# Two re-orderings in a decoder kernel: the quadrants of apply in the first cross attention, and the place of the small products in the second

## The edit

In the first cross attention the second sequence of a pair has its heads' halves swapped between the two banks of scores and in V, so that the four products of one column block in apply go from both row halves to both column halves. Apply signals once at its end and writes one bank a sequence, not one bank for half the heads; project waits for both copies. In the second, the small products move to even tiles, for all engines behind the peak and ahead of the projection, and the two applies of an odd tile follow each other.

```diff
--- before.py
+++ after.py
@@ -543,7 +543,7 @@
...
-            applied, c_cp = signal("applied", 32), signal("c_cp", 32)
+            applied, c_cp = signal("applied", 16), signal("c_cp", 32)
...
                 for b in range(2):
                     w.wait_ge(*free[V_BANK + b])
                     for r in range(2):
-                        m = e.matmul(ps[64 * r:64 * r + 56, V_BANK + b, :], ck[:, 2 * t + b, :], wr[:, r],
+                        m = e.matmul(ps[64 * r:64 * r + 56, V_BANK + b, :], ck[:, 2 * t + b, :], wr[:, r ^ b],
                                      start=True, stop=True)
                     m.then_inc(v_mm.sem, 1)
...
                             for r in range(2):
                                 rows = slice(64 * r, 64 * r + 64)
-                                m = e.matmul(ps[64 * b:64 * b + 56, r, 56 * c:56 * c + 56], qT[rows, i, c % 4, n:n + 56],
+                                m = e.matmul(ps[64 * b:64 * b + 56, r ^ b, 56 * c:56 * c + 56], qT[rows, i, c % 4, n:n + 56],
                                              kT[rows, i, c % 4, n:n + 56], start=False, stop=True, skip_group_check=True)
                     m.then_inc(scored.sem, 1)
@@ -640,23 +640,24 @@
 
                 def apply(t):
                     w.wait_ge(*v_cp(2 * t + 2))
-                    for g in range(2):
-                        w.wait_ge(*free[C_BANK + g])
-                        w.wait_ge(*p_cp(2 * t + g + 1))
-                        for c in range(4 * g, 4 * g + 4):
-                            for b in range(2):
-                                for r in range(2):
-                                    n = 128 * (c % 4) + 64 * b
-                                    m = e.matmul(ps[64 * r:64 * r + 64, C_BANK + g, n:n + 64],
-                                                 V[64 * r:64 * r + 56, t % 2, b, 64 * c:64 * c + 64],
-                                                 PT[64 * r:64 * r + 56, c, 64 * b:64 * b + 64], start=True, stop=True)
-                        m.then_inc(applied.sem, 1)
-                        free[C_BANK + g] = c_cp(2 * t + g + 1)
+                    for b in range(2):
+                        w.wait_ge(*free[C_BANK + b])
+                    for c in range(8):
+                        w.wait_ge(*p_cp(2 * t + c // 4 + 1))
+                        for b in range(2):
+                            for r in range(2):
+                                o = 64 * (r ^ b)
+                                m = e.matmul(ps[o:o + 64, C_BANK + b, 64 * c:64 * c + 64],
+                                             V[64 * r:64 * r + 56, t % 2, b, 64 * c:64 * c + 64],
+                                             PT[64 * r:64 * r + 56, c, 64 * b:64 * b + 64], start=True, stop=True)
+                    m.then_inc(applied.sem, 1)
+                    for b in range(2):
+                        free[C_BANK + b] = c_cp(2 * t + b + 1)
 
                 def project(t):
                     w.wait_ge(*free[O_BANK])
                     for c in range(8):
-                        w.wait_ge(*c_cp(2 * t + c // 4 + 1))
+                        w.wait_ge(*c_cp(2 * t + 2))
                         m = e.matmul(ps[:, O_BANK, 0:128], CT[:, c, :], wo[:, c, :], start=(c == 0), stop=(c == 7))
                     m.then_inc(projected.sem, 1)
                     free[O_BANK] = joined(t + 1)
...
                 if t >= 2:
-                    w.wait_ge(*applied(2 * t - 2))
+                    w.wait_ge(*applied(t - 1))
...
                             if t >= 2:
-                                w.wait_ge(*applied(2 * t - 2))
+                                w.wait_ge(*applied(t - 1))
...
                     early(e, w, t, "exped")
                     if 1 <= t <= NT:
-                        for g in range(2):
+                        for b in range(2):
                             if t >= 2:
                                 w.wait_ge(*projected(t - 1))
-                            w.wait_ge(*applied(2 * t - 1 + g))
-                            e.copy(CT[:, 4 * g:4 * g + 4, :], ps[:, C_BANK + g, :].rearrange("p (c n) -> p c n", c=4)) \
+                            w.wait_ge(*applied(t))
+                            e.copy(CT[:, :, 64 * b:64 * b + 64], ps[:, C_BANK + b, :].rearrange("p (c n) -> p c n", c=8)) \
                                 .then_inc(c_cp.sem, 1)
...
                 if b + 1 < B:
-                    f[9].append(("full", b + 1))
+                    f[10].append(("full", b + 1))
...
-                    f[11].append(("turn", b - 1))
+                    f[4].append(("fold", b - 1))
+                    f[6].append(("turn", b - 1))
                 if b >= 3 and b % 2:
-                    for kt, step in ((1, "out"), (3, "norm"), (6, "scale"), (7, "finish")):
+                    for kt, step in ((0, "out"), (3, "norm"), (6, "scale"), (8, "finish")):
                         f[kt].append((step, (b - 3) // 2))
                 if b == 2:
-                    f[3].append(("query", 3))
+                    f[2].append(("query", 3))
...
                 for n in range(B * NK + 2):
                     b, kt = divmod(n, NK)
+                    steps = side(b)[kt] if n < B * NK else []
+                    small = [x for x in steps if x[0] in ("full", "fold", "turn", "out", "finish", "query")]
+                    singles = [x for x in steps if x[0] in ("keys", "values")]
                     if n < B * NK:
                         yield ("score", b, kt)
                         if kt < 6 and b + 1 < B:
                             yield ("peak", b + 1, 6 + kt)
                         if kt >= 6 and b + 2 < B:
                             yield ("peak", b + 2, kt - 6)
-                    steps = side(b)[kt] if n < B * NK else []
-                    short = [x for x in steps if kt % 2 and x[0] in ("full", "fold", "turn", "out", "finish", "query")]
+                        yield from small
                     if n >= 3 and n % 2:
                         yield ("apply", *divmod(n - 3, NK))
-                        yield from short
                         yield ("apply", *divmod(n - 2, NK))
-                    singles = [x for x in steps if x[0] in ("keys", "values")]
                     yield from singles
-                    yield from [x for x in steps if x not in short and x not in singles]
+                    yield from [x for x in steps if x not in small and x not in singles]
```

More of the change, by code:

```diff
@@ L1733, in side @@
                 if b >= 1:
-                    f[5].append(("fold", b - 1))
-                    f[11].append(("turn", b - 1))
+                    f[4].append(("fold", b - 1))
+                    f[6].append(("turn", b - 1))
                 if b >= 3 and b % 2:
-                    for kt, step in ((1, "out"), (3, "norm"), (6, "scale"), (7, "finish")):
+                    for kt, step in ((0, "out"), (3, "norm"), (6, "scale"), (8, "finish")):
                         f[kt].append((step, (b - 3) // 2))
                 if b == 2:
-                    f[3].append(("query", 3))
+                    f[2].append(("query", 3))
                 if b and b + 2 < B:
```

## What the kernel has to compute

```python
# layer 0: 16 heads of 64; the causal mask leaves the first 56 context rows
q = (query @ Wq + bq).reshape(B, T, H, Dk)
k = (key @ Wk + bk).reshape(B, S, H, Dk)
v = (value @ Wv + bv).reshape(B, S, H, Dv)
q = q * (1.0 / jnp.sqrt(jnp.asarray(Dk, q.dtype)))
scores = jnp.einsum('bthd,bshd->bhts', q, k)
causal = jnp.tril(jnp.ones((T, S), scores.dtype))
attn = jax.nn.softmax(scores + NEG_INF * (1.0 - causal), axis=-1)
out = jnp.einsum('bhts,bshd->bthd', attn, v).reshape(B, T, H * Dv) @ Wo + bo
...
# layer 1: 16 heads of 8, rotary, over all 1500 context rows
q = _rope((x_query @ Wq.T).reshape(B, T_q, h, d).transpose(0, 2, 1, 3), T_q)
k = _rope((x_kv @ Wk.T).reshape(B, T_k, h, d).transpose(0, 2, 1, 3), T_k)
v = (x_kv @ Wv.T).reshape(B, T_k, h, d).transpose(0, 2, 1, 3)
attn = jax.nn.softmax(jnp.einsum('bhqd,bhkd->bhqk', q, k) * SCALE, axis=-1)
out = jnp.einsum('bhqk,bhkd->bhqd', attn, v).transpose(0, 2, 1, 3).reshape(B, T_q, DIM) @ Wo.T
```

## Where the time went without the edit

| | |
|---|---|
| measured time | 1364.77 us |
| profiled execution, its time / span | 1372.08 / 1370.2 us |
| busy over the span: TensorE, VectorE, ScalarE, GpSimd | 1251.2, 1063.5, 799.3, 837.6 us |
| 180 to 210 us (first cross attention), TensorE / VectorE / ScalarE | 30.00 / 24.07 / 12.99 us |
| 800 to 1000 us (second cross attention), TensorE / VectorE / ScalarE | 197.69 / 177.02 / 164.03 us |
| peak reduction (L2127), 384 of them | 454.4 us, 1195 ns each |
| scores of the first cross attention (L626), 1024 matmuls | 17.6 us |
| one "full" product (L2019), from its start to that of the apply behind it | 0.31 us (904.09 to 904.40) |
| granted TensorE clock, 800 to 1200 us | 1.00 |

### Its profile

How to read it: one execution, slowest core, us unless ns; L and a number is a source line. 1 busy time by engine, 2 the same in 40 slices (tenths; PEclk the granted TensorE clock), 3 DMA queues, 4 the chain that set the end, 5 groups by cost and what they waited for, 6 DMA issues and landing times.

```text
span 1370.2 us, 41872 instructions
## 1 busy us (share of the span) xinstructions
PE 1251.2 (91%) x17134; PEld 868.9 (63%) x17134; DVE 1063.5 (78%) x1817; ACT 799.3 (58%) x1760; POOL 837.6 (61%) x839
## 2 busy tenths in 40 slices
PE   6877999998897899668989999999999999987998
PEld 4546777878894666425556556566656656555976
DVE  6796686765676888687878988988988987885556
ACT  2442335336563333137768888888888887877441
POOL 6674332161566666468758778778777877765033
PEclk9887999999999899979999999999999999999999
DMA  5000900004521503284675656656756665545112
GB/s 142 1 2 1 286 33 2 2 27 122 167 62 32 87 1 79 80 162 125 142 155 116 152 133 115 156 130 123 152 137 131 132 142 101 134 108 164 34 48 55
DMA packets 84847, 136.15 MB, mean 99 GB/s; under 512 B 19809, under 2 KB 68322, under 8 KB 81314
## 3 DMA queue, kind: packets, MB, share of 16 engines
q1 hardware_dynamic: 80946, 125.87, 39.8%
q0 software_dynamic: 3712, 7.61, 1.9%
HBM read 98.38 MB, written 40.76 MB: 102 GB/s over the span
## 4 chain that ended last, share of the span: by engine, by line
PE 48%; DVE 3%; ACT 3%; issue 2%; DMA 1%; POOL 1%; SPq 0%; ACTq 0%; DVEq 0%; POOLq 0%
PE ps L2050 12%; PE ps L2034 8%; PE ps L1987 7%; PE ps L1996 6%; PE ps L2010 5%; ACT ARENA L2206 2%; PE ps L2512 2%; PE ps L2476 2%; DVE ARENA L2127 2%; PE ps L2523 1%; PE ps L2059 1%; PE ps L2486 1%; PE ps L2019 1%; DMA ARENA<-key_parts 1%; DMA ARENA<-last_slots 0%
## 5 line engine op out<-in xcount | busy, mean ns | idle before, releaser
L2127 DVE TENSOR_REDUCE ARENA<-ps 112x2 f32<-112x1000 f32 x384 | 454.4, 1195 | 82.5 <-PE ps L2010 77.9
L2206 ACT ACTIVATE ARENA<-ps 128x448 f32<-128x448 f32 (+1 forms) x768 | 376.4, 548 | 83.1 <-PE ps L2034 81.6
L2255 POOL TENSOR_TENSOR ARENA<-ARENA 64x500 f32<-64x500 f32 x192 | 220.0, 1146 | 35.0 <-ACT ARENA L2184 11.2
L2050 PE MATMUL ps<-ARENA 128*17 128x112 f32 x6144 | 211.5, 263 | 0.3 <-ACT ARENA L2218 0.2
L2034 PEld LDWEIGHTS ps<-ARENA 64*128 64x128 bf16 (+1 forms) x3072 | 87.1, 96 | 132.9 <-ACT ARENA L2206 81.3
L2050 PEld LDWEIGHTS ps<-ARENA 128*17 128x17 f32 x6144 | 129.8, 97 | 58.1 <-issue 48.4
L2010 PE MATMUL ps<-ARENA 64*112 64x500 bf16 x768 | 150.9, 385 | 11.5 <-DVE ARENA L2127 8.9
L2034 PE MATMUL ps<-ARENA 64*128 64x112 bf16 (+1 forms) x3072 | 144.3, 213 | 17.6 <-ACT ARENA L2206 11.3
L131 POOL TENSOR_TENSOR rs<-rs,mhalf 128x1 f32<-128x1 f32 x96 | 70.9, 739 | 118.6 <-DVE rs L126 118.3
L2261 POOL TENSOR_TENSOR ARENA<-ARENA 128x500 f32<-128x500 f32 x96 | 134.5, 1401 | 8.6 <-DVE ARENA L2120 1.1
L2266 POOL TENSOR_TENSOR ARENA<-ARENA 128x500 bf16<-128x500 f32 x96 | 102.8, 1083 | 40.0 <-ACT ARENA L2190 40.0
(11 more groups left out here) (331 smaller groups left out, 2353.6 us busy)
## 6 DMA issues: line engine op xcount, KB each, us to landing
ARENA<-key_parts SPq DMA_DIRECT2D x192, 187.5 KB, 5.0
ARENA<-in_ctxT SPq DMA_DIRECT2D x96, 250.0 KB, 3.3
key_parts<-ARENA SPq DMA_DIRECT2D x64, 375.0 KB, 3.8
slots<-in_c_blank SPq DMA_DIRECT2D x2, 1472.0 KB, 12.8
results<-ARENA SPq DMA_DIRECT2D x42, 64.0 KB, 1.8
last_slots<-in_c_blank SPq DMA_DIRECT2D x1, 2144.0 KB, 13.4
ARENA<-in_L_ffn_W SPq DMA_DIRECT2D x1, 2048.0 KB, 8.7
ARENA<-in_L_ffn_W SPq DMA_DIRECT2D x4, 512.0 KB, 9.9
```

The source lines that it names most:

```text
L2050: m = e.matmul(ps[32 * c:32 * c + 17, 3, 112 * u:112 * u + 112], V[b % 3][0:ROWS[kt], kt, x, :], Pb[0:ROWS[kt], n % NP_, 112 * x:112 * x + ...
L2127: e.tensor_reduce(mxp[0:112, b % 2, 2 * g:2 * g + 2, ch], ps[0:112, b1:b1 + 2, 0:500], AX, ALU.max) \
L2206: e.activation(Pb[0:ROWS[kt], n % NP_, 448 * h:448 * h + 448], ps[0:ROWS[kt], b1[h], 0:448], ACT.Exp, bias=0.0, scale=1.0).then_inc(exped. ...
L2255: e.tensor_tensor(T2[r:r + 64, :], T0[64 - r:128 - r, n % 2, :], sin[64 - r:128 - r, sl], ALU.mult) \
```

## Measured

The kernel now needs 2.6% more time.

The changed kernel takes 1404.63 us (1398.35 to 1410.5) against 1368.49 of the kernel before in the same runs: ratio 1.0262, 95% interval 1.0232 to 1.0292, so 2.6% slower. The profiled execution took 1406.79 us, its span is 1405.0.

The account below looks back on a forecast made before the run. TensorE was taken to set the pace in the second cross attention. From 1364.8 us, net +23 there (36 of waits added, 13 saved by unsplit applies) and -9 in the first attention gave 1379 us, range 1348 to 1400.

Parts of the forecast that it names:

- 0.20 for each of 116 products: Second cross attention, apply: an unsplit pair takes 0.96 us against 2 x 0.58 split, 0.20 less; 0.11 net was taken.
- The credit of 0.6 us: Second cross attention: 0.6 us an element of existing waits would go, taken off the new waits, leaving 1.25 an element.
- its rivals: Strongest way to no loss: VectorE without lag, waits 0.5 us an element, first attention giving 16: 1350 us; no own chance.

## Looking back

### Why the prediction was right in direction and wrong in size

**Main cause.** The change makes the kernel 2.6% slower because in the second attention a tile with a projection now also has a small product, and scores, projections and small products share three PSUM banks in turn (PSUM is the memory that TensorE writes to). Score (two), small product (one) and projection (one) are four. So a keys projection waits for the first exponential of its own tile, and the next score for VectorE's small operation, which is queued behind a 1.2 us reduction. In the traces idle time of TensorE before scores and keys projections rose from 19.0 to 78.0 us, and the stage, from the first to the last of the 32 "full" adds, from 649.5 to 696.4. With the same products put back in tiles without a projection, and nothing else of the change undone, the kernel took 1373.1 us instead of 1404.6. With TensorE's order kept as changed, but the small products in other banks and VectorE's part ahead of the reduction, it took 1375.5; each of the two alone gave 1387.6 and 1387.5. What the second attention's part costs in all is more than the 36 us, as the first attention gains 8: 44 us, of which these two kernels leave 11 and 14.

**That TensorE sets the pace in the second attention: right.** It had been busy 197.69 of 200 us. Its idle time in the stage rose by 55.1 us, its busy time fell by 8.2, and the stage took 46.9 us more.

**That undivided applies save 0.11 us for each small product, 13 us in all: the right kind, somewhat less in size.** Apply itself is busy 23.0 us less (211.5 to 188.5), as 0.20 for each of 116 products would have it. TensorE's busy time in the stage, where the small products now cost changes of their own, fell by 8.2. Nothing measured the saving alone: the kernel with the small products in odd tiles, ahead of undivided applies, lost it to another wait, of small products for ScalarE's copy of the projection before, 20.0 us between 650 and 1200 us.

**That the waits would be 0.9 us for "full", 0.4 for "fold", 0.25 for "out" and 0.3 for the projection an element, less 0.6 for waits that go: here the step failed.** The four parts add up to 1.85 us, and 59.0 us over 31 elements are 1.9. That the sum came so near is luck, as the parts were off in both directions: "full" measured 0.54 (16.8 us over 31) instead of 0.9, "fold" 0.52 instead of 0.4, "out" 0.1 (3.0 us) instead of 0.25, the projection's wait 0.7 instead of 0.3, as it came 67 times at 0.32 us (21.6 us). The credit of 0.6 us was the mistake. It stood on no row, and there was little to give: all idle time of TensorE in the stage was 27.0 us, 0.87 an element. What went of it was 3.7 us put down to issue and some 3.4 in a few single waits for GpSimd and a transfer, together 0.2 an element; against that, scores wait 15.1 us for the exponential where it was 11.3, and peaks wait 8.7 us for VectorE where it was 8.9. One wait for "full" did go, that of the keys projection's weight load, 7.4 us in 26 times, but hardly a product had been late by it: the keys projection had 1.4 us of idle time in all. Without the credit, 1.85 x 29 - 13 - 9 gives 1396 from 1364.8, and with it the forecast was 1379. The rest is that 29 elements were counted where 31 paid, and that the median of the kernel before was 1368.5 in the runs of the comparison.

**That it would be slower: right.** But it was not forecast with confidence: slower by over 1% had a chance of 0.47, faster 0.26, within 1% 0.27.

**That the first attention gives 9 us, as apply frees up to 16 and the projection behind it waits for half of that: right.** With the first attention's part alone the kernel took 1364.6 us against 1371.0, ratio 0.9943, 8 us (3 to 13). Apply fell from 33.3 to 18.9 us, and the projection's waits rose from 1.0 to 6.5, which is 8.9 us. Apply fell since its four products of a column block now go to four different quadrants of the array, where they had gone to two. In the timelines one sees both cases; L650 is apply, L660 or L661 project, L775 ScalarE's copies, and each product counts as two. First the kernel before, then the changed one:

```profile
187.65 1.95 PE L660 MATMUL ps<-ARENA 128*128 128x128 f32 x16
...
195.54 2.08 PE L650 MATMUL ps<-ARENA 56*64 56x64 f32 x64
...
199.16 1.05 PE L660 MATMUL ps<-ARENA 128*128 128x128 f32 x8
```

```profile
186.79 1.95 PE L661 MATMUL ps<-ARENA 128*128 128x128 f32 x16
...
194.69 1.16 PE L650 MATMUL ps<-ARENA 56*64 56x64 f32 x64
...
197.39 1.95 PE L661 MATMUL ps<-ARENA 128*128 128x128 f32 x16
...
229.56 1.05 ACT L775 COPY ARENA<-ps 128x512 f32<-128x512 f32 x2
...
230.76 2.02 PE L661 MATMUL ps<-ARENA 128*128 128x128 f32 x16 [0.84 <-ACT ARENA L775]
```

From project to project it is 10.60 us at 186.79, where the kernel before needed 11.51 (187.65 to 199.16): 0.91 us gained, the whole of apply's. At 230.76 project waits 0.84 us for ScalarE's copies, and the gain is gone. The Trainium skill, "TensorE: Matmul & The Clock Gate", part 3, "Packing small matmuls", says that small products at different tile positions run at the same time in the array; this trace agrees, with 32 products in 1.16 us instead of 2.08.

**A further limit that was not considered.** Neither the forecast nor its rivals had a chain through GpSimd: its sum comes late, so ScalarE's cast waits, the exponentials behind the cast come late, and the score waits for them. In the changed kernel it cost nothing between 650 and 1200 us. With VectorE's part ahead of the reduction it came to 11.5 us of the score's waits in that stretch, with the small products in other banks to 14.0, with both to 24.7. That its removal would give this time back was not tried.

### What to carry to other kernels

Before an operation is moved in a stream in which several kinds take banks in turn, write down for two neighbouring tiles who takes each bank next and when its reader is done: with three banks, a fourth taker in one tile makes TensorE wait for a reader of the same tile. Small work goes where its bank is read by an engine with time before the next taker, even if that splits a run of matmuls. And a credit for waits that "will go" needs its own row; here TensorE had only 27 us of idle time in 650 to give.

### What the runs showed of the hardware that was not expected

Instructions that nobody touched changed their length, on VectorE one way and on GpSimd the other. VectorE's product of two tiles in SBUF (500 columns) and GpSimd's products of 500 columns, both fp32, in the groups of 600 to 1250 us, first of the kernel before and then of the changed kernel with its small products in the banks of the next peak:

```profile
L2120 DVE TENSOR_TENSOR ARENA<-ARENA 128x500 f32<-128x500 f32 x87 | 74.8, 860 | 0.0
...
L2255 POOL TENSOR_TENSOR ARENA<-ARENA 64x500 f32<-64x500 f32 x174 | 195.8, 1125 | 32.5 <-ACT ARENA L2184 11.0 <-issue 3.4 <-POOL ARENA L2279 2.8
```

```profile
L2123 DVE TENSOR_TENSOR ARENA<-ARENA 128x500 f32<-128x500 f32 x87 | 58.7, 675 | 0.0
...
L2258 POOL TENSOR_TENSOR ARENA<-ARENA 64x500 f32<-64x500 f32 x173 | 245.3, 1418 | 22.9 <-issue 3.4 <-POOL ARENA L2282 2.9 <-ACT ARENA L2187 1.5
```

The same instructions: VectorE's went from 860 to 675 ns, GpSimd's from 1125 to 1418. In the changed kernel itself it is 671 and 1230. With the small products put back in odd tiles it is 833 and 1139, near the kernel before. The Trainium skill, "SBUF — State Buffer", section "SBUF: two separate sides", states that a VectorE instruction with two inputs in SBUF and a GpSimd one that reads SBUF share a port pair, and that whichever starts first keeps it for its whole instruction while the other is blocked. These rows fit that, though no run here isolates it.

With the longer GpSimd instructions its sum comes later, ScalarE's cast waits for it, and with the cast the exponentials and TensorE. Over the whole run the cast waited 13.4 us in 7 times in the kernel before (GpSimd 1125 ns), 28.7 us in 21 times with the small products in other banks (1418 ns), and 33.3 us in 32 times when VectorE's part stood ahead of the reduction as well (1327 ns). The two last stand the other way round, so the length is not all of it, and no run changed GpSimd alone: that its slowness is the cause is argued, not shown.
